# A recurrent and a feed-forward branch on eight cores: order of the first loads, gates computed in the feed-forward stage, last chunk cut

### What is the reference?

```python
def _L0_attn_ref(x, ...):              # 16 heads of 64, chunks of C = 64 tokens
    q, k, v = proj(Wq), proj(Wk), proj(Wv)
    k = k / norm(k)
    def t_step(M, kv):                 # token by token inside a chunk
        M = M - alpha * (M k) k^T + beta * v k^T
    def chunk_step(M, qkv):
        attn = softmax(causal(qi @ ki^T * scale))
        chunk_out = attn @ vi + 0.1 * qi @ M     # M as it was before this chunk
        M, _ = scan(t_step, M, kv)
        return M, chunk_out
    return out @ Wo.T
def _L0_ffn_ref(x, ...):
    scores = x @ w_router
    idx = top_k(scores, 512)           # 512 of the 2048 tokens of a row
    x_sel = x[idx]; h = rmsnorm(x_sel)
    x_attn = attention(h) @ W_out.T
    h2 = rmsnorm(x_sel + x_attn)
    x_ff = silu(h2 @ W1.T) * (h2 @ W2.T) @ W3.T
    return x.at[idx].set(x_sel + x_attn + x_ff)
xn = layernorm(x)
s = _L0_attn_ref(xn, ...)
g = silu(_L0_ffn_ref(xn, ...))         # unselected tokens: silu(xn)
return x + s * g
```

### What was edited?

- Start: SyncE issues row 0's first x tiles ahead of the constants; `g12` and `tok` are loaded after the layer norm, row 1's first x tiles at chunk 5. The first eight normalized tiles are turned by TensorE and copied by ScalarE into `xnT`, not stored to DRAM and loaded transposed. The load of Wo is issued after the first chunk's `scale_kv`; the weight casts are spread over 28 chunks, not 32.
- `qproj` of window 0 alternates between two PSUM banks.
- The last chunk (n = 31) of each row has no `level` steps, `gram`, `mask_G` or `scale_kv`.
- Feed-forward start: the transposed load of h and the load of Wv for row 0 are issued at chunk 29; TensorE waits for one signal in place of two barriers. Slabs of W1/W2: seven buffers for five, four of them in the room of `wo_sb`, which is saved to DRAM in bf16 and loaded back.
- Gates: `silu(xn)` of all 16 tiles of a row is computed in its feed-forward layers (GpSimd issues a load of x and a store of g per tile, two buffers), and the 512 selected rows are scattered into `g_dram`. The last stage loads g beside x and s, with no Silu and no gather, and each tile has its own chunk.
- Row 1's first two `xnT` windows are loaded during row 1's w1/w2/w3 products.

```diff
-    SLABS = 5
-    GROUPS = NCH // 4 + 1
+    SLABS = 7
...
+        def q_bank(w, hp):
+            return AB if w == 0 and hp % 2 else KB
...
+        last_at = [n for n in range(1, NCH) if n % 2 or n <= 4 or n >= 6]
+        last_at.remove(NCH - 3)
+        last_tiles, firsts = [], iter(range(NT))
+        for n in last_at:
+            last_tiles.append((1, (n - 6) // 2) if n >= 6 and n % 2 == 0 else
+                              (1, NT - 3) if n == NCH - 1 else (0, next(firsts)))
+        last_tiles += [(1, NT - 2), (1, NT - 1)]
+        last_at += [NCH, NCH]
+        load_at = [min(max(0, n - 2), NCH - 4) for n in last_at[:-3]] + [NCH - 2, NCH, NCH]
...
+        def load_last(e, i):
+            r, m = last_tiles[i]
+            if i >= 4:
+                e.wait_ge(*of("y", i - 4))
+            e.wait_ge(*of("s stored", r, m))
+            load(e, f"ex{i % 4}", xe_t[i % 4][:], x_in[r, rows(m), :], "ex", i)
+            load(e, f"es{i % 4}", se_t[i % 4][:], s_dram[r, rows(m), :], "es", i)
+            load(e, f"eg{i % 4}", g_t[i % 4][:], g_dram[r, rows(m), :], "eg", i)
...
         def sync_program(e):
-            for t, d in ((id_bf, ident_bf_d), (id_f32, ident_f32_d), (ones_sb, ones_d), (lowtri_sb, lowtri_d),
-                         (smask_sb, smask_d), (fmask_sb, fmask_d), (wrb_sb, wrouter_d), (ab_sb, ab_raw)):
+            load_x(e, 0, 0)
+            load(e, "id", id_bf[:], ident_bf_d[:, :], "identity")
+            load_x(e, 0, 1)
+            load(e, "wr", wrb_sb[:], wrouter_d[:, :], "router")
+            for j in (2, 3):
+                load_x(e, 0, j)
+            for t, d in ((id_f32, ident_f32_d), (ones_sb, ones_d), (lowtri_sb, lowtri_d), (smask_sb, smask_d),
+                         (fmask_sb, fmask_d), (ab_sb, ab_raw)):
                 load(e, "cs", t[:], d[:, :], "consts")
...
             for j in range(NT):
-                store_xnb(e, 0, j)
+                if j >= 2 * 4:
+                    store_xnb(e, 0, j)
...
+                if n == 2:
+                    e.wait_ge(*of("wo"))
+                    load(e, "wos", wob_dram.rearrange("(k p) o -> p k o", p=128), wo_sb[:], "wo stored")
...
                 if n == 29:
+                    ff_first(e, 0)
                     load_index(e, 1)
...
+            e.wait_ge(*of("w2 mm", 1, KFF - 1))
+            load(e, "wob", wo_sb[:], wob_dram.rearrange("(k p) o -> p k o", p=128), "wo back")
+            e.wait_ge(*of("f2 mm", 1, NCAP - 1))
+            load_window(e, 1, 0)
+            e.wait_ge(*of("w2 mm", 1, KFF - 1))
+            load_window(e, 1, 1)
             barrier(e, "sync", "second")
-            load_window(e, 1, 0)
-            load_window(e, 1, 1)
...
+        def gate_rows(e, r):
+
+            e.wait_ge(*of("wout mm", r, NCAP - 1, 1))
+            for j in range(NT + 1):
+                if j < NT:
+                    if j >= 2:
+                        e.wait_ge(*of("g stored", r, j - 2))
+                    sig.up(f"gx{j % 2}", e.dma_start(out=gate_t[j % 2][:], in_=x_in[r, rows(j), :]), 16)
+                    sig.mark(("gx", r, j), f"gx{j % 2}")
+                if j:
+                    e.wait_ge(*of("g", r, j - 1))
+                    sig.up(f"gs{(j - 1) % 2}", e.dma_start(out=g_dram[r, rows(j - 1), :], in_=gate_t[(j - 1) % 2][:]), 16)
+                    sig.mark(("g stored", r, j - 1), f"gs{(j - 1) % 2}")
...
+        def gate(e, r, j):
+            e.wait_ge(*of("gx", r, j))
+            ac_done(e.activation(gate_t[j % 2][:], gate_t[j % 2][:], AF.Silu, bias=nmr_sb[r][:, j:j + 1],
+                                 scale=rstd_sb[r][:, j:j + 1]), "g", r, j)
...
                 ac_done(e.activation(su_sb[o % 2][:], pb[2 * (o % 2)], AF.Silu), "silu", r, o)
+                if o and o % 2 == 0:
+                    gate(e, r, o // 2 - 1)
+            for j in range(KFF // 2 - 1, NT):
+                gate(e, r, j)
             for qb in range(NCAP):
...
             for n in range(NCH):
                 ac_chunk(e, 1, n)
-                if n % 4 == 3:
-                    last_gate(e, n // 4)
             ac_chunks_end(e, 1)
-            last_gate(e, GROUPS - 1)
...
+        def turn_x(e, j):
+
+            e.wait_ge(*of("xnb", 0, j))
+            if j >= 2:
+                e.wait_ge(*of("x turned", j - 2))
+            for kt in range(8):
+                inst = e.transpose(x_bank(j)[:, kt, :], xnb_t[j % 2][:, rows(kt)], id_bf[:])
+            pe_done(inst, "xt mm", j)
...
             ahead = n + 1 < NCH
-            level(e, r, n, 0)
+            if ahead:
+                level(e, r, n, 0)
...
         def tensor_program(e):
+            e.wait_ge(*of("identity"))
+            for j in range(8):
+                turn_x(e, j)
             e.wait_ge(*of("consts"))
-            e.wait_ge(*of("consts dv"))
...
             pe_chunks_end(e, 0)
-            barrier(e, "tensor", "feed forward")
+            passed("tensor", "feed forward")
+            e.wait_ge(*of("s", 0, NT - 1, 1))
             pe_feed_forward(e, 0)
             pe_feed_forward(e, 1)
-            barrier(e, "tensor", "second")
+            passed("tensor", "second")
+            e.wait_ge(*of("xp", 1, 1, NCAP - 1))
```

More of the change, by code:

```diff
@@ L147, in build_program @@
     s_dram = internal("s_dram", [R, T, D], BF16)
-    gp_dram = [internal(f"gp_dram{i}", [CAP, D]) for i in range(R)]
+    g_dram = internal("g_dram", [R, T, D])
     wqkvb_dram = internal("wqkvb_dram", [D, 3 * D], BF16)
@@ L249, in build_program @@
         wA_sb = ar.al([128, 8, D], BF16)
+        mk_x = ar.mark()
+        xsel_sb = ar.al([128, NCAP, D], F32)
+        mk_z = ar.mark()
+        z_sb = ar.al([128, NCAP, D], F32)
         mk_wB = ar.mark()
@@ L256, in build_program @@
         oT_sb = ar.al([128, 8, CAP], BF16)
-        w12_sb = [ar.al([128, 8, 256], BF16) for _ in range(3)]
+        w12_sb = [ar.al([128, 8, 256], BF16) for _ in range(SLABS - 4)]
+        ar.reset(mk_wo)
+        w12_sb += [ar.al([128, 8, 256], BF16) for _ in range(4)]
         ar.reset(mk_z)
@@ L269, in build_program @@
         w3a_sb.append(ar.al([128, KFF - 16, 512], BF16))
+        su_sb = [ar.al([128, CAP], F32)]
+        ar.reset(mk_x)
+        w3b_sb = [ar.al([128, 16, 512], BF16)]
         ar.reset(mk_wB)
[L271 to L274, removed]
+        w3b_sb.append(ar.al([128, KFF - 16, 512], BF16))
+        gate_t = [ar.al([128, D], F32) for _ in range(2)]
+        su_sb.append(ar.al([128, CAP], F32))
         w3_sb = (w3a_sb, w3b_sb)
@@ L369, in load_index, with store_y @@
             sig.mark(("idx", r), f"ix{r}")
[L371 to L385, removed]
+        def load_last(e, i):
[6 more added lines that the diff above has]
+            load(e, f"eg{i % 4}", g_t[i % 4][:], g_dram[r, rows(m), :], "eg", i)
+        def store_y(e, i):
+            r, m = last_tiles[i]
+            e.wait_ge(*of("out", i))
+            load(e, f"ey{i % 4}", y_out[r, rows(m), :], xe_t[i % 4][:], "y", i)
         def ff_slab(e, r, o):
@@ L398, in ff_begin @@
                 e.wait_ge(*of("w2 mm", r - 1, KFF - 1))
+            else:
+                e.wait_ge(*of("out mm", 0, NCH - WIN - 1))
+                e.wait_ge(*of("casts"))
             for kt in range(8):
@@ L420, in ff_rest @@
             w3 = w3b_dram.rearrange("(k p) o -> p k o", p=128)
-            for o in range(3):
+            for o in range(SLABS):
                 ff_slab(e, r, o)
@@ L464, in sync_program @@
                     store_s(e, 0, (n - 4) // 2)
+                if n == 2:
+                    e.wait_ge(*of("wo"))
+                    load(e, "wos", wob_dram.rearrange("(k p) o -> p k o", p=128), wo_sb[:], "wo stored")
+                if n == 5:
+                    for j in range(4):
+                        load_x(e, 1, j)
                 for j in ahead_of(n):
@@ L494, in sync_program @@
                     store_s(e, 1, (n - 4) // 2)
[L495 to L502, removed]
+                for i in range(len(last_tiles)):
+                    if load_at[i] == n:
+                        load_last(e, i)
+                    if last_at[i] == n - 1:
+                        store_y(e, i)
             for m in (NT - 2, NT - 1):
                 store_s(e, 1, m)
[L505 to L509, removed]
+                load_last(e, 2 * NT - 2 + (m + 2 - NT))
+            for i in range(2 * NT - 3, 2 * NT):
+                store_y(e, i)
             barrier(e, "sync", "end")
@@ L553, in scatter_tokens @@
             e.wait_ge(*of("ranks", r))
+            e.wait_ge(*of("late consts"))
             sig.up("sc", e.indirect_dma_start(
@@ L571, in gather_rows, with scatter_gate @@
             sig.mark(("xr", r), f"xg{r}")
[L573 to L579, removed]
+        def gate_rows(e, r):
[10 more added lines that the diff above has]
+                    sig.mark(("g stored", r, j - 1), f"gs{(j - 1) % 2}")
+        def scatter_gate(e, r, last):
+            for i in range(2):
+                e.wait_ge(*of("g stored", r, NT - 2 + i))
```

(85 more changed lines are left out.)

123 lines of the change are left out of this document (65 added, 58 removed), and 8 rows, old and new, of the table SEMS.

### What did one profiled run look like?

The page is one execution under the profiler, slowest core; times in us unless marked ns, Lnnn a source line. Parts: engine busy times, 40 slices in busy tenths (PEclk is TensorE's granted clock), DMA queues, the critical chain, the costliest instruction groups (busy, mean ns, idle before and its releaser), DMA issues.

```text
span 2153.4 us, 67507 instructions; the slowest of 8 cores (2119.5 to 2153.4 us)
## 1 busy us (share of the span) xinstructions
PE 1520.7 (71%) x26864; PEld 894.3 (42%) x27040; DVE 1058.8 (49%) x1891; ACT 941.7 (44%) x1917; POOL 402.3 (19%) x378
## 2 busy tenths in 40 slices
PE   0047877787886762666899666994987888787772
PEld 0025544555554441233344333442655555455450
DVE  2537756676775544233212333111655665575573
ACT  1215545676664551143210433111656566556562
POOL 0002223322213330133000330000212122212211
PEclk9999988899998885776999877997999999999995
DMA  9941485453324343511435212403022231231333
GB/s 197 213 116 26 69 80 91 99 120 65 49 43 83 90 92 111 191 40 40 153 107 186 93 40 103 152 30 98 4 90 50 97 106 51 90 115 38 102 106 114
DMA packets 187953, 201.15 MB, mean 93 GB/s; under 512 B 108288, under 2 KB 132352, under 8 KB 187520
## 3 DMA queue, kind: packets, MB, share of 16 engines
q1 hardware_dynamic: 110752, 154.10, 22.9%
q0 software_dynamic: 76896, 42.71, 12.5%
HBM read 188.67 MB, written 69.75 MB: 120 GB/s over the span
## 4 chain that ended last, share of the span: by engine, by line
PE 60%; issue 14%; ACT 9%; DVE 7%; DMA 4%; SPq 3%; POOL 1%; DVEq 0%; another core or an unknown queue 0%; ACTq 0%; POOLq 0%
PE pbW L1167 16%; PE pbW L1184 11%; PE pbW L1295 5%; PE pbW L1215 5%; ACT AR L634 4%; PE pbW L1387 4%; PE pbW L1473 4%; PE pbW L1488 4%; PE pbW L1478 4%; PE pbW L1175 3%; SPq L352 2%; DVE AR L966 1%; PE pbW L1375 1%; ACT AR L756 1%; DMA xnb_dram<-AR 1%
## 5 line engine op out<-in xcount | busy, mean ns | idle before, releaser
L634 ACT ACTIVATE AR<-pbW 128x512 bf16<-128x512 f32 (+2 forms) x1107 | 606.7, 603 | 588.5 <-PE pbW L1175 277.4
L1167 PE MATMUL pbW<-AR 64*64 64x64 bf16 (+1 forms) x18272 | 484.3, 204 | 215.4 <-issue 92.2
L1167 PEld LDWEIGHTS pbW<-AR 64*64 64x64 bf16 x18272 | 407.3, 113 | 360.7 <-issue 357.5
L966 DVE TENSOR_TENSOR AR<-pbW,AR 128x512 bf16<-128x512 f32 x384 | 264.9, 690 | 388.9 <-ACT AR L634 258.1
L1184 PE MATMUL pbW<-AR 128*64 128x512 bf16 x2048 | 299.4, 416 | 29.2 <-DMA AR<-xnb_dram 17.4
L521 POOL TENSOR_TENSOR AR<-AR,na_sb 128x512 bf16<-128x512 bf16 x64 | 66.5, 1039 | 1018.6 <-DVE AR L946 797.1
L536 POOL TENSOR_TENSOR AR<-AR,frec_sb 128x256 bf16<-128x256 bf16 (+1 forms) x64 | 80.1, 1252 | 397.0 <-DVE frec_sb L1092 397.0
L1184 PEld LDWEIGHTS pbW<-AR 128*64 128x64 bf16 x2048 | 103.6, 116 | 117.5 <-issue 59.7
L1215 PE MATMUL pbW<-AR 128*128 128x512 bf16 x460 | 114.5, 390 | 26.0 <-DVE AR L957 13.2
L1295 PE MATMUL pbW<-AR 128*128 128x512 bf16 x494 | 123.5, 394 | 11.1 <-issue 5.5
L1175 PE MATMUL pbW<-id_bf,AR 64*64 64x64 bf16 x3040 | 85.5, 196 | 42.5 <-POOL AR L531 17.4
(11 more groups left out here) (112 smaller groups left out, 1776.4 us busy)
## 6 DMA issues: line engine op xcount, KB each, us to landing
AR<-x SPq DMA_DIRECT2D x64, 512.0 KB, 6.2
AR<-w12b_dram SPq DMA_DIRECT2D x44, 512.0 KB, 3.3
y<-AR SPq DMA_DIRECT2D x32, 512.0 KB, 3.4
AR<-wqkvb_dram SPq DMA_DIRECT2D x12, 1024.0 KB, 9.5
w12b_dram<-w POOLq DMA_DIRECT2D x22, 512.0 KB
xnb_dram<-AR SPq DMA_DIRECT2D x32, 256.0 KB
s_dram<-AR SPq DMA_DIRECT2D x32, 256.0 KB, 4.6
AR<-w3b_dram SPq DMA_DIRECT2D x4, 2048.0 KB, 11.1
```

The costliest lines, as they stand in the source:

```text
L634: ac_done(e.activation(out, in_, AF.Copy), *label)
L966: dv_done(e.tensor_tensor(after, NU_B[:, :, 1, :], before, ALU.add), "U", r, n, li)
L1167: inst = e.matmul(out[half(i), hp], lhsT[half(i), hp, :], rhs[half(i), hp], start=first and hp in starts, stop=True, skip_group_check=True ...
```

### How long did it take before?

| What | Value |
|---|---|
| median of the runs | 2161.56 us |
| time of the profiled execution | 2154.91 us |
| span of its slowest core, which the profile shows | 2153.4 us (8 cores: 2119.5 to 2153.4) |
| PE, DVE, ACT, POOL busy over the span | 71%, 49%, 44%, 19% |
| 0 to 110 us: PE busy | 0 us; DMA moved 167, 235, 200, 211 GB/s in its four parts |
| 829 to 870 us (row 0's recurrence to the feed-forward layers): PE busy | 5.08 of 41 us, granted clock 0.59 |
| 870 to 1100 us (feed-forward, row 0): PE busy | 172.61 of 230 us, clock 0.81, DMA 106 GB/s |
| 1330 to 1370 us (feed-forward, row 1, first product pair): PE busy | 35.29 of 40 us, clock 0.91, DMA 211 GB/s |
| 1700 to 2090 us (recurrence, row 1): busy | PE 306.02, DVE 239.24, ACT 236.27, POOL 82.58 of 390 us, clock 0.93 |
| 2090 to 2153 us: PE busy | 17.27 of 63 us |

### Did it help?

Run time went down by 3.5%.

The changed kernel takes 2089.74 us (median of four runs, 2082.22 to 2091.04) against 2163.51 us before (the three runs named above and a fourth): ratio 0.965, 95% interval [0.962, 0.968], 74 us less. The forecast was 2043 us, between 2010 and 2085, a gain of 118 us: the direction was right, 44 us of the gain did not come.

The account below looks back on a forecast made before the run. TensorE was taken to pace the recurrence and to wait for transfers at the seams. Gains of 38 + 13 + 25 + 10 + 47 + 13 = 146 us, less 20 and 8, left 118 us: 2043 us, between 2010 and 2085.

Parts of the forecast that it names:

- gates in the feed-forward layers: Feed-forward stage: gates move 16 MB more per row and a late x tile holds ScalarE and the products; 20 us given back.
- lower clock: Whole kernel: a lower clock where TensorE idles less; 8 us given back.
- second seam: The second seam between stages, before row 1's recurrence: a gain of 10 us.
- tail: Kernel's end, beginning with a load of x: without Silu, gather and the last chunk's levels, a gain of 13 us.
- strongest counter-case: Gates stall every second slab of both rows, early transfers slow row 0's last chunks, most seam gain lost: 2175 us; slower 0.02.
- Start: Before the first chunk's projection at 138.06 us: some 20 MB must land at 200 to 235 GB/s; a gain of 38 us.
- Window 0's q projections: Window 0, both rows: projections stand 2.83 us apart and take 1.90; closing seven gaps per row gains 13 us.
- Seam to the feed-forward layers: Feed-forward start: the values' projection runs inside TensorE's wait for a weight load, as Wv and h come early; 25 us gain.
- Row 1's recurrence: Row 1's recurrence: ScalarE's table load and four Silu leave the chain, 5.9 us eight times; a gain of 47 us.

### Why was the prediction right in direction and too hopeful in size?

The change made the kernel faster, 2163.5 -> 2089.7 us (ratio 0.965). The main cause is idle time of TensorE at the borders of the stages that went away, 72.5 us in all: 37.4 us at the start, 23.2 us between row 0's recurrence and the feed-forward layers, and 11.9 us in the first q projections. ScalarE's Silu, taken off the path of row 1's recurrence, shortened that stage by 45.6 us net, but moving the gates through DRAM cost about as much elsewhere, and row 0's recurrence lost 18.7 us. Stage times here are means of 8 cores, from one traced execution each.

**The step that failed** is the price of what was moved. The forecast gave back 20 us for the gates in the feed-forward layers and 8 us for a lower clock, and put the early transfers of row 0's recurrence and the load of g in the last stage at nothing. Measured were 33.5 us for the gates and 9.9 us of the second seam's gain that did not come; row 0's recurrence 18.7 us slower; the load of g 22 to 32 us, hidden in a stage whose sum came out by luck. The tail lacked 7 us more. The forecast's own strongest counter-case named stalls behind the gates' transfers and a slower row 0; both came, but smaller than the gains, and the chunks that slowed were chunk 2 and those around 10, 13 and 18, not the last ones.

**Start: 38 us forecast, 37.4 measured. The number is right, the reason in part.** The forecast argued that the bytes that have to land set it. The first K projection moved from 138.1 to 100.7 us. With Wo's load alone put back at the start it stood at 110.0 us, and the mean rate stayed near 200 GB/s (28.05 MB in 136 us before, 19.89 MB in 102 us after, 23.20 MB in 112 us with Wo back). So bytes count. But the forecast's "some 20 MB" took weights at 4 MB each, as they are read, and a rate at which the trace counts 2.1 MB each, as they are written; that its total met 19.89 MB is luck. And the chain before also ran through the store and the transposed loads that the change dropped: SyncE's issuing of those loads alone is some 40% of the chain from 60 to 138 us. Core 2, before:

```profile
70.95 6.91 SPq L352
77.90 2.55 SPq L352
80.49 5.10 SPq L352
92.17 5.58 DMA xnb_dram<-AR
```

After the change the last x tile on the chain (core 5) lands at 67.90 us, and the 32 us from there to the first K projection are layer norm, ranking and small products, not transfers. How much the bytes gave and how much the shorter path of x was not run apart. Nor was the order of the loads: x ahead of the constants let the layer norm begin at 5.23 us instead of after 32.68, but it then waited for further x tiles.

**Window 0's q projections: 13 us forecast, 11.9 measured. Right.** Two banks close the 0.9 us gap behind each of the eight projections: 15.66 us for all 64 products in one unbroken piece. This is read from the traces; no run has the two banks alone.

**Seam to the feed-forward layers: 25 us forecast, 23.2 measured. Right,** by the traces alone as well. The value projection now runs while the q and k weights of the first heads are still on their way.

**Row 0's recurrence: nothing forecast but a share of 8 us for a lower clock; 18.7 us slower measured. This step was missing.** The mean granted clock of the stage hardly fell (0.914 before, 0.910 after). What slowed it were transfers moved into it. With the weight casts and the first loads of row 1's x put back to their old times, and the new store of Wo moved to chunk 20, the stage fell from 677.9 to 667.3 us, chunk 10 from 32.3 to 22.9 (before: 23.5). TensorE's waits with nothing to be seen ("issue") rose from 66.8 to 82.4 us by the change and fell to 69.0 with these transfers put back: they carry most of the loss. Which of the three transfers costs most was not tried; chunk 2, where Wo is loaded and stored, gave 4.6 us. The other 8 us over the kernel before, and the gain of the end that is also lost (the last interval between score products fell from 25.8 to 15.3 us), are not explained by a run.

**Gates in the feed-forward layers: 20 us given back in the forecast, 33.5 measured, and the 10 us of the second seam as well. The size of this term was wrong, and its mechanism half named.** The forecast saw ScalarE held up by a late x tile. That is there: w1/w2 went from 78.8 to 83.2 and 84.8 us and back to 78.9 with no gates. Waits of the changed kernel on core 5, 996 to 1153 us, from row 0's first W1 product to row 1's q/k projections:

```profile
ACT AR L808 <- DMA AR<-x: 76.2, 14, 8.0
DVE AR L1175 <- ACT AR L846: 49.6, 8, 8.9
```

One such stall in the timeline (ScalarE, then TensorE): the Silu of a gate waits 7.99 us for its x tile, the Silu of two slabs queue behind it, and a W1 product waits 2.97 us for them.

```profile
1043.18 1.24 ACT L808 ACTIVATE AR<-AR,nmr_sb,rstd_sb 128x1024 f32<-128x1024 f32 x1 [7.99 <-DMA AR<-x]
1044.33 1.06 ACT L846 ACTIVATE AR<-pbW 128x512 f32<-128x512 f32 x2
```

```profile
1045.05 2.35 PE L1550 MATMUL pbW<-AR 128*128 128x512 bf16 x8 [2.97 <-ACT AR L846]
```

What was not seen is the length of the rotation. A tile's load (5.4 us), Silu (1.24) and store (6.0), with two buffers, come to about 7 us a tile: GpSimd issues loads at 1094 and 1101 us, and 16 tiles end just behind w3. GpSimd, then the rest of the seam, core 5:

```profile
1093.81 0.53 POOL L605 DMA_DIRECT2D AR<-x  x1 [5.87 <-DMA g_dram<-AR]
1094.32 0.54 POOL L609 DMA_DIRECT2D g_dram<-AR  x1
1100.95 0.53 POOL L605 DMA_DIRECT2D AR<-x  x1 [6.09 <-ACT AR L808]
...
1124.71 0.54 POOL L609 DMA_DIRECT2D g_dram<-AR  x1 [7.13 <-ACT AR L808]
1129.84 1.02 POOL L618 DMA_INDIRECT g_dram<-AR,idx_sb  x1 [4.59 <-DMA g_dram<-AR]
```

```profile
1143.57 2.48 DVE L1138 CAST AR<-pbW 128x512 bf16<-128x512 f32 x4 [22.13 <-DMA g_dram<-AR,idx_sb]
...
1144.41 9.19 PE L1452 MATMUL pbW<-AR 128*128 128x512 bf16 x32 [16.86 <-DVE AR L1138]
```

The last store, issued at 1124.71 us, holds the scatter (1129.84), whose landing holds VectorE (1143.57), which holds TensorE for 16.86 us. Four gates fewer per row ended it: the value projection of row 1 fell from 33.6 to 21.5 us, the seam to row 1's recurrence from 26.1 to 11.6, the kernel to 2056.98 us. No gates at all gave 2043.18 us, 46.6 us less than the changed kernel and, by chance, the time forecast.

**Row 1's recurrence: 47 us forecast, 45.6 measured. The number was met by luck.** The forecast took ScalarE's table load and four Silu off the chain, eight times 5.9 us. Taking Silu and gather out of the kernel before gave 64.4 us there and 7.0 in the tail (2087.2 us in all). The forecast priced the waits for ScalarE nearly rightly (53 us less, 6.6 a stop); what it lacked is the clock. TensorE was granted the lower of its two clock levels, 1.2 GHz and not 2.4, for 75 to 105 us of the stage before (by core) and for 20 to 51 us without Silu and gather. The stage's granted clock rose from 0.92 to 0.97, and its busy time fell with it:

| TensorE in row 1's recurrence, us, mean of 8 cores | before | changed | before, no Silu and gather | changed, no load of g |
|---|---|---|---|---|
| busy | 502.8 | 490.9 | 490.0 | 481.9 |
| waits for ScalarE | 75.4 | 21.7 | 22.3 | 22.1 |
| waits put down to issue | 28.9 | 51.4 | 29.3 | 27.9 |
| granted clock | 0.92 | 0.96 | 0.97 | 0.97 |

The 8 us that the forecast gave back "for a lower clock where TensorE idles less" thus have the wrong sign in this stage: TensorE idles less, and the clock granted is higher. No run shows a loss of that kind.

The changed kernel kept less than 64.4 us because it loads g beside x and s, 102 GB/s in place of 74, and spread over all chunks. With the load of g alone left out, the stage fell by 31.7 us to 547.0 (22 to 32 us, as this stage's time scatters from profile to profile), 23.5 us of it in waits put down to issue. A ScalarE saving was partly exchanged for a TensorE wait. The two errors, 17 us too few for the stops and none for the transfers, nearly cancel together with what the rest of the change gives in this stage, the last chunk's dropped levels among it (559.9 to 547.0 us, with neither kernel gating or loading g).

**The issue waits are waits for instructions; the trace bears that out.** They fall inside runs of like products that wait for no semaphore (eight products, 2.25 us of nothing, eight more, at 164.16 to 166.72 us, core 5). The trace also has a DMA queue of instructions, which brings 16 KB packets:

```profile
q8 instruction: 221, 3.62, 0.7%
```

Of the 208 issue waits over 0.6 us in row 1's recurrence of the changed kernel (all cores), 190 end 2.1 to 3.0 us after such a packet starts; of the 109 waits as long that end with a semaphore, 15 do. Packets start 5.8 us apart on average, so chance would give about one in six. In the kernel before it is 100 of 108. The Trainium skill, page "Runtime: NRT & Kernel Launch", section "Instruction fetch mechanics", says that each engine's sequencer fetches its instructions in blocks through a DMA queue of its own, and that crossing a block is "mostly hidden". The queue is in this trace; that the crossing stays hidden is not borne out here, 51.4 us in 578.7. How other transfers make a packet late is not shown: the packets of this stage last 1.1 us on average with the load of g and without it.

**Tail: 13 us forecast, 5.8 measured.** The last two tiles still need s stored first and then loads; the load of x stands 22.4 us before the end, where it stood 26.1 us before it. Silu and gather alone account for 7.0 us, by the run that dropped them; the dropped levels of the last chunk lie in the recurrence, not here.

**Second seam: 10 us forecast, 0.1 measured.** TensorE starts its K projection there at once (1434.51 us on core 5), but ScalarE waits there for the scatter of row 1, VectorE for ScalarE, and the q projections for VectorE:

```profile
1453.53 0.60 ACT L718 ACTIVATE AR<-pbW 128x512 f32<-128x512 f32 x1 [9.10 <-DMA g_dram<-AR,idx_sb]
...
1454.24 0.69 DVE L995 TENSOR_REDUCE AR<-AR 128x8 f32<-128x512 f32 x1 [20.09 <-ACT AR L718]
...
1458.03 16.29 PE L1274 MATMUL pbW<-AR 128*128 128x512 bf16 x64 [19.87 <-DVE AR L1003]
```

With gates of twelve tiles per row the seam took 11.6 us, so 14.5 us were there to be had.

Summed up, the move of the gates gave 64.4 + 7.0 = 71 us. It cost 22 to 32 us for the load of g, 40.6 us in the feed-forward stages and seams (the stages of the run with no gates against the changed kernel: 10.2 in w1/w2, 3.4 in w3, 12.3 and 14.7 at the seams), and up to 7 us for the scatter: 62 to 80 us. By this sum the move by itself gained or lost no more than 9 us, and most or all of the 74 us come from the rest of the change. This is put together from four runs; the change with the gates left where they were was not run.

### What carries over to other kernels?

Work taken off a busy engine and parked in another stage has to be costed as a rotation (load + operation + store, divided by the buffers) against the length of the stage that shall hide it; what waits for the last piece of it is the first to look at. So are the transfers that the new stage and the old one now need to hand the data over. An engine that works in order should not wait for a transfer between two operations that TensorE needs. Where a stage is paced by thousands of small products, as row 1's recurrence here, added DMA traffic can be a cost even when bandwidth is far from full.

### What did the runs show of the hardware that was not expected?

- TensorE idles with no wait to be seen, and more so beside more DMA traffic: 28.9 us of row 1's recurrence (mean of 8 cores) at 74 GB/s (core 5), 51.4 us at 102 GB/s, 27.9 us at 81 GB/s with the load of g left out. In the five kernels that have the stage as changed it is 45 to 52 us. The stage lost 22 to 32 us to one 0.5 MB load per tile, 32 tiles.
- Nine in ten of these waits over 0.6 us (190 of 208) end 2.1 to 3.0 us after a 16 KB packet of the instruction queue starts.
- Stops of TensorE behind another engine cost more than their length: with eight stops gone, waits fell by 53 us, and busy time by another 13 us, at a granted clock of 0.97 for 0.92.
- At the start a core's transfers run at a mean of 195 to 207 GB/s in the three kernels traced; taking Wo's 2.1 MB (as the trace counts it) out moves the first projection by 9.3 us.
- What waits for the four indirect stores of 128 rows goes on 8.2 to 14.4 us after the last is issued in row 0's case (8 cores, the changed kernel and those with fewer or no gates), where the next row's weight loads are issued beside them, and 3.6 to 4.3 us after it in row 1's. They keep 7 us of the first of these seams even when no gate delays them (value projection of row 1 21.3 us with no gates, 13.9 before, with plain stores).
